# Attention scores in plain f32 on row tiles of TensorE, with maxima and exponentials on separate score tiles

### Which function is being tuned?

```python
x = _layernorm(features, ln_g, ln_b)
q_s = (x @ wq + bq)   # 8 heads of 16; k_s and v_s alike
q_p = (x @ wqp + bqp) # 8 heads of 12; k_p alike
logits_s = jnp.einsum('bhid,bhjd->bhij', q_s, k_s) * d ** (-0.5)
dot = jnp.einsum('bhipk,bhjpk->bhij', q_p, k_p)
pdist2 = qsq[..., :, None] + ksq[..., None, :] - 2.0 * dot
logits = logits_s - pdist2 * pscale[None, :, None, None]
attn = jax.nn.softmax(logits, axis=-1)
out_s = jnp.einsum('bhij,bhjd->bhid', attn, v_s)
```

### What was edited?

Q and k stay plain f32 with each head in its own 32 partitions (`qf`, `kf`); the split, `spread`, `qop` and `kop` are gone. A score matmul contracts over one head's 32 rows, so four heads lie in four row tiles of TensorE. A unit first makes the two heads of a pair for the maxima, then two heads of the other pair for the exponentials; the maximum is taken off by an additional f32r matmul of 4 rows for each (`lesser` by `mrow`). The spread matmuls and the copies of their results are gone; `scoresT(0)` and `scoresT(1)`, which stood at the start of a pass, are in `unit(0)` and `unit(1)`.

```diff
-    spread = sb("spread", [KP, 4, 4, KP], F32R)
...
-    qop = sb("qop", [KP, 2, 4, 2 * TP], F32R)
-    kop = sb("kop", [KP, 2, 4, 2 * TP], F32R)
+    qf = sb("qf", [KP, UN, 2, TP])
+    kf = sb("kf", [KP, UN, 2, TP])
+    lesser = sb("lesser", [KP, 2, HT], F32R)
+    mrow = sb("mrow", [KP, 2, TP], F32R)
...
+            def unit(n):
+
+                G, hs, ht = n // 2, n % 2, 1 - n % 2
+
+                if score and n == 0:
+                    pe.wait_ge(s_kf, b + 1)
+                if att and n == 0:
                     pe.wait_ge(s_q2, a + 1)
...
+                if score and att:
+                    w(pe, s_e, 4 * a + n)
+                elif score and n >= 2:
                     pe.wait_ge(s_m, 4 * b + n - 1)
...
+                if score:
+                    for t in range(2):
+                        for u in range(2):
+                            rows = slice(32 * (2 * hs + u), 32 * (2 * hs + u) + 32)
+                            ins = mm(ring[hs][0:HT, u, t * TP:t * TP + TP], qf[rows, i_ring(r, 2), G, half(t)],
+                                     kf[rows, i_ring(r, 2), G, :], start=True, stop=True)
+                    ins.then_inc(s_S, 1)
+                if att and n > 0 and score:
+                    pe.wait_ge(s_m, 4 * b + n)
+                elif att and n > 0:
+                    w(pe, s_e, 4 * a + n - 1)
                 if att:
...
+                    for t in range(2):
+                        for u in range(2):
+                            rows = slice(32 * (2 * ht + u), 32 * (2 * ht + u) + 32)
+                            mm(ring[ht][0:HT, u, t * TP:t * TP + TP], kf[rows, i_ring(r, 1), G, half(t)],
+                               qf[rows, i_ring(r, 1), G, :], start=(t == 0), stop=False, skip_group_check=True)
+                if att:
+                    for t in range(2):
+                        for u in range(2):
+                            rows = slice(32 * (2 * ht + u), 32 * (2 * ht + u) + 4)
+                            ins = mm(ring[ht][0:HT, u, t * TP:t * TP + TP], lesser[rows, G, :], mrow[rows, i_par(r, 1), :],
+                                     start=False, stop=True, skip_group_check=True)
+                    ins.then_inc(s_ST, 1)
...
-            if att:
-                scoresT(0)
-                scoresT(1)
             if tok:
                 convolution(i_par(r, 4), (3,))
...
+            if score or att:
+                unit(0)
             if tok:
                 convolution(i_par(r, 4), (4,)).then_inc(s_cv, 1)
-            if score:
-                scores(0)
...
-            if score:
-                scores(1)
+            if score or att:
+                unit(1)
...
-            if proj:
-                spread_q(0)
-                spread_q(1)
...
-            if proj:
-                spread_k(0)
-                spread_k(1)
...
-                V.tensor_copy(qop[MAX_ROW:KP, i_par(r, 2)].rearrange("p g (k c) -> p (g k) c", k=2),
-                              b6[MAX_ROW:KP, 0:TP].unsqueeze(1).to_broadcast([KP - MAX_ROW, HEADS, TP])).then_inc(s_q2, 1)
+                V.tensor_copy(mrow[:, i_par(r, 2), :], b6[:, 0:TP]).then_inc(s_q2, 1)
```

More of the change, by code:

```diff
@@ L41 @@
 SETUP = 8
[L42 to L50, removed]
+FILLS = 8
+PACK = {"columns": 12, "wq": 2 * KP, "wk": 2 * KP, "wv": KP, "wo": KP, "wr": NEXP, "ident": KP, "selm": KP, "cst": 7,
         "qcst": 64, "ps8": HEADS, "zwt": ZT}
@@ L176, in tower_tokens @@
     s_q = sem("s_q_psum")
[L177 to L182, removed]
+    s_qf = sem("s_q_copied")
     s_k = sem("s_k_psum")
@@ L185, in tower_tokens @@
     s_kk = sem("s_k_whole")
-    s_kh = sem("s_k_high")
-    s_kl = sem("s_k_low")
+    s_kf = sem("s_k_copied")
     s_v = sem("s_v_psum")
@@ L281, in _ @@
     def _(pool):
-        fills = ((gx[:, :, :, TOK:TP], 0.0), (yT[:, :, TOK:TP], 0.0), (mp[:, :, 0:MAX_ROW], 0.0), (mp[:, :, MAX_ROW:KP], 1.0), (va[:, :, :, :, DH:32], 1.0),
-                 (mhalf[:], -0.5), (mv[:], 1.0), (ones[:], 1.0 / E), (npix[:], 1.0 / NPIX),
-                 (spread[:].bitcast(F32), 0.0))
+        fills = ((gx[:, :, :, TOK:TP], 0.0), (yT[:, :, TOK:TP], 0.0), (mp[:], 0.0), (va[:, :, :, :, DH:32], 1.0),
+                 (mhalf[:], -0.5), (mv[:], 1.0), (ones[:], 1.0 / E), (npix[:], 1.0 / NPIX))
         assert len(fills) == FILLS
@@ L351, in body @@
             a, b, p, c = i + 1, i + 2, i + 3, i + 4
-            def scoresT(n):
-                G, t = n // 2, n % 2
-                if n == 0:
+            def unit(n):
[3 more added lines that the diff above has]
+                if att and n == 0:
                     pe.wait_ge(s_q2, a + 1)
-                if n < 2:
-                    pe.wait_ge(s_kc, 2 * p - 1 + n if not isinstance(p, int) else min(2 * p - 1 + n, 2 * NI))
-                elif score:
+                if score and att:
+                    w(pe, s_e, 4 * a + n)
+                elif score and n >= 2:
@@ L400, in convolution @@
                 return ins
-            def spread_q(n):
-                if n == 0:
-                    pe.wait_ge(s_ql, p + 1)
-                if score:
[L406 to L413, removed]
             def values(G):
@@ L437, in body @@
             if score:
-                w(pe, *((s_on, i + 1) if last else (s_ql, p)))
+                w(pe, *((s_on, i + 1) if last else (s_qf, p)))
                 for t in range(2):
@@ L456, in body @@
                 pe.wait_ge(s_xT, p + 1)
-                w(pe, *((s_ve, b + 1) if score else (s_ql, p)))
+                w(pe, *((s_ve, b + 1) if score else (s_qf, p)))
                 for G in range(2):
@@ L460, in body @@
                 ins.then_inc(s_q, 1)
-            if score:
-                scores(1)
+            if score or att:
+                unit(1)
             if proj:
-                w(pe, *((s_s, i + 1) if last else (s_kl, p)))
+                w(pe, *((s_s, i + 1) if last else (s_kf, p)))
                 for G in range(2):
@@ L491, in body @@
                 ins.then_inc(s_sb, 1)
-            if att:
-                scoresT(2)
+            if score or att:
+                unit(2)
             if proj:
@@ L501, in body @@
             if att:
-                scoresT(3)
-            if att:
                 pe.wait_ge(s_e, 4 * a + 2)
                 if proj:
-                    pe.wait_ge(s_ql, p + 1)
+                    pe.wait_ge(s_qf, p + 1)
                 elif score:
@@ L509, in body @@
                 values(0)
-            if score:
-                scores(2)
-                scores(3)
+            if score or att:
+                unit(3)
             if more:
@@ L525, in body @@
                 values(1)
+            if score:
+                pe.wait_ge(s_ms, b + 1)
+                w(pe, s_kf, p + 1 if proj else 0)
+                for t in range(2):
+                    ins = nc.tensor.transpose(b6[:, half(t)], mp[:, t, :], ident[0:HT, 0:HT])
+                ins.then_inc(s_mt, 1)
             if tok:
@@ L558, in exponentials @@
             def exponentials(n):
-                G, t = n // 2, n % 2
+                G, pair = n // 2, 1 - n % 2
                 act.wait_ge(s_ST, 4 * a + n + 1)
                 w(act, s_pv, 2 * a - 1 + G)
[L562 to L571, removed]
+                activation(pT[:, G, 2 * pair:2 * pair + 2],
+                           ring[pair][0:HT, :, 0:2 * TP].rearrange("p u (t c) -> p u t c", t=2), ACT.Exp).then_inc(s_e, 1)
             if last:
@@ L575, in body @@
             if att:
+                exponentials(0)
+            if proj:
+                act.wait_ge(s_q, p + 1)
+                for G in range(2):
+                    ins = activation(qf[:, i_ring(r, 3), G, :], b5[:, G * TP:G * TP + TP], ACT.Identity, bias=qbias[:, G:G + 1])
+                ins.then_inc(s_qf, 1)
+            if att:
                 exponentials(1)
             if proj:
[L578 to L582, removed]
                 act.wait_ge(s_k, p + 1)
@@ L596, in body @@
                 exponentials(2)
-                exponentials(3)
             if proj:
                 act.wait_ge(s_kk, p + 1)
[L600 to L603, removed]
+                activation(kf[:, i_ring(r, 3)], b6[:, 0:2 * TP].rearrange("p (g c) -> p g c", g=2), ACT.Copy).then_inc(s_kf, 1)
+            if att:
+                exponentials(3)
             if att:
@@ L610, in body @@
                 activation(xT[:, i_par(r, 4), :], b7[:, 0:TP], ACT.Copy).then_inc(s_xT, 1)
-            if proj:
-                operand(kop, s_rk, s_kc, 0)
-                operand(kop, s_rk, s_kc, 1)
         pipeline(act, body)
@@ L657, in _ @@
                         ALU.add)
[L661 to L667, removed]
         for G in range(2):
-            for low in range(2):
-                at = 2 * 4 * KP + MAX_ROW + HEADS * low + 4 * G
-                ins = V.tensor_copy(flat[:, at:at + 3 * (KP + 1) + 1:KP + 1], ident[:, 29 + G:29 + G + 97:32])
+            V.tensor_copy(lesser[:, G, :], cst[:, 5 + G:6 + G].to_broadcast([KP, HT]))
```

(46 more changed lines are left out.)

### What did one profiled run look like?

How to read it: one execution, slowest core, us unless ns; L and a number is a source line. 1 busy time by engine, 2 the same in 40 slices (tenths; PEclk the granted TensorE clock), 3 DMA queues, 4 the chain that set the end, 5 groups by cost and what they waited for, 6 DMA issues and landing times. The chain is left out here.

```text
span 1324.5 us, 28283 instructions
## 1 busy us (share of the span) xinstructions
PE 1048.5 (79%) x9013; PEld 910.0 (69%) x9013; DVE 955.1 (72%) x3126; ACT 645.4 (49%) x1281; POOL 431.5 (33%) x563
## 2 busy tenths in 40 slices
PE   5999999999999999999999999997011387767700
PEld 4888888888888888888888888885011366645500
DVE  4788888888888888888888888875477543343125
ACT  0566666666666665666666666663000143322207
POOL 3322232222323223222232322300000267777755
PEclk8999999999999999999999999997555598888955
DMA  4001011010110101101011000000710023333346
GB/s 147 1 8 32 6 29 29 7 31 6 30 29 6 31 6 29 29 6 31 6 30 29 6 9 7 10 7 10 238 43 0 16 52 54 53 66 54 39 113 240
DMA packets 55298, 52.09 MB, mean 39 GB/s; under 512 B 18783, under 2 KB 50464, under 8 KB 55000
## 3 DMA queue, kind: packets, MB, share of 16 engines
q1 hardware_dynamic: 43992, 43.17, 10.8%
q0 software_dynamic: 11264, 8.40, 4.8%
HBM read 35.58 MB, written 21.50 MB: 43 GB/s over the span
## 5 line engine op out<-in xcount | busy, mean ns | idle before, releaser
L311 POOL TENSOR_TENSOR rs<-ve,mhalf 85x4 f32<-85x4 f32 x68 | 68.2, 1003 | 669.3 <-DVE ve L689 669.3
L710 DVE TENSOR_REDUCE smax<-ring 85x4 f32<-85x676 f32 x256 | 207.5, 850 | 15.4 <-PE ring L383 13.5
L562 ACT ACTIVATE pT<-ring 85x680 f32<-85x680 f32 x256 | 187.3, 732 | 50.2 <-PE ring L368 48.4
L568 ACT ACTIVATE qop<-ring 128x680 fp32r<-128x680 f32 x128 | 94.0, 738 | 126.4 <-PE ring L392 125.2
L368 PE MATMUL ring<-qop,kop 128*85 128x170 f32 x1024 | 133.2, 263 | 3.6 <-DVE qop L791 1.6
L399 PE MATMUL bank<-gx,tokpack 128*128 128x170 f32 x640 | 131.6, 321 | 1.7 <-ACT stat L594 1.7
L383 PE MATMUL ring<-kop,qop 128*85 128x170 f32 x1024 | 132.5, 261 | 0.1
L301 POOL TENSOR_TENSOR gx<-xz,tokpack 128x169 f32<-128x169 f32 x256 | 124.9, 518 | 0.0
L791 DVE CAST qop<-bank 32x1360 fp32r<-32x1360 f32 x64 | 101.1, 1580 | 29.4 <-PE bank L537 29.4
L368 PEld LDWEIGHTS ring<-qop,kop 128*85 128x85 f32 x1024 | 104.2, 156 | 17.9 <-ACT kop L568 12.8
L383 PEld LDWEIGHTS ring<-kop,qop 128*85 128x85 f32 x1024 | 103.7, 153 | 17.3 <-issue 16.9
(11 more groups left out here) (211 smaller groups left out, 2335.5 us busy)
## 6 DMA issues: line engine op xcount, KB each, us to landing
xz<-in_xz SPq DMA_DIRECT2D x64, 182.5 KB, 2.6
acc_rows<-h_rows SPq DMA_DIRECT2D x1, 5408.0 KB, 21.6
fin<-acc_rows SPq DMA_DIRECT2D x7, 768.0 KB, 5.6
out_tokens<-fout SPq DMA_DIRECT2D x7, 768.0 KB, 3.4
w<-in_W SPq DMA_DIRECT2D x16, 256.0 KB, 3.1
h_rows<-h SPq DMA_DIRECT2D x64, 42.5 KB
h_rows<-h SPq DMA_DIRECT2D x64, 42.0 KB
tokpack<-in_tokpack SPq DMA_DIRECT2D x1, 1165.0 KB, 7.6
```

What stands on the lines that cost most here:

```text
L562: activation(pT[:, G, :, t, :].rearrange("p (u g) c -> p u g c", u=2), ring[n % 2][0:HT, :, 0:2 * TP].rearrange("p u (g c) -> p u g c", g= ...
L568: activation(to[:, i_par(r, 3), 2 * n:2 * n + 2, :], ring[n % 2][:, :, 0:2 * TP], ACT.Copy).then_inc(copied, 1)
L710: V.tensor_reduce(mx[:, t, 4 * G:4 * G + 4].rearrange("p (u g) -> p u g", u=2), ring[n % 2][0:HT, :, 0:2 * TP].rearrange("p u (g c) -> p u ...
```

### What were the times without the change?

| | before |
|---|---|
| time, median of 3 runs | 1328.6 us |
| profiled execution | 1326.12 us, span 1324.5 us |
| PE (TensorE matmul) busy | 1048.5 us, 79% of the span |
| DVE (VectorE) busy | 955.1 us, 72% |
| ACT (ScalarE) busy | 645.4 us, 49% |
| POOL (GpSimd) busy | 431.5 us, 33% |
| mean granted TensorE clock | 0.899 of full |

### What happened to the run time?

Change in run time: -0.67%.

The changed kernel takes 1318.75 us (median of 6 runs, 1310.75 to 1325.04) where the kernel before takes 1327.9 us (6 runs): a ratio of 0.9933 with a 95% interval of 0.9914 to 0.9952. It is faster by 9 us; 88 us were forecast. The profiled execution took 1325.04 us with a span of 1323.1 us, the longest of the six; the one of before 1326.12 us. PE is busy 1008.8 us, DVE 855.7 us, ACT 477.3 us, POOL 428.8 us; the mean granted clock is 0.878.

The account below looks back on a forecast made before the run. TensorE, busy 288.90 of 300 us, was taken to bound the loop over the images. Its work falling 2.1 us, less 0.7 us of new waits, gave 1.4 us an image, 64 times, 90 us less: 1240 us, range 1175 to 1310.

Parts of the forecast that it names:

- new waits: At the start of a pass and in the units, for exponentials and maxima: 0.7 us an image added.
- The score matmuls: On TensorE, 32 plain f32 and 16 short f32r matmuls added: 5.4 us an image, or some 3.8 with more overlap.
- scores and spread: Removed from TensorE: 2.9 us of spread matmuls and some 3.6 us of f32r score matmuls, together 6.5 us an image.
- the strongest way to a slower kernel: Row tiles on TensorE do not overlap: 5.2 us more an image, about 1660 us; chance of slower 0.13.
- The 1.21 us that the forecast read for eight score records: Time on TensorE of eight old f32r score matmuls, claimed as up to 1.21 us, used to price the 32 removed.
- the sum was cut for pipelining: The 32 removed f32r score matmuls on TensorE were put at some 3.6 us an image with the pipelining.
- TensorE's work as a whole: TensorE's work in the loop over images falls by 1.1 to 2.7 us an image; 2.1 us taken.
- The experts' part: The part of the kernel outside the loop over the images; claimed to stay as it is.

### Why the prediction of 1240 us was wrong

The forecast was a gain of 88 us: TensorE bounds the loop over the images; its work falls by 2.1 us a pass, new waits cost 0.7 us, and 1.4 us times 64 are left. The measured gain is 9 us. The kernel takes 1318.75 us where it took 1327.9. The main cause is on TensorE itself: the new score units save 2.26 us a pass, but the work beside them takes 1.9 us more, 0.7 of it new waits and 1.2 of it next to changes between the whole array and its tiles, which the forecast put at nothing. On top, half-clock stretches take back 14 us.

**The score matmuls: right.** By the starts of TensorE's records, scores and spread took 6.22 us a pass before (6.5 were forecast) and the new score units take 3.96 us. That is 2.26 us less, where 2.1 were taken. Row tiles do overlap: eight f32 score matmuls start in 0.56 us where 0.26 us each in turn would be 2.1 us. So the strongest way to a slower kernel, row tiles that do not overlap, did not come. The 1.21 us that the forecast read for eight score records stood in the half-clock stretch of before; at full clock the same group takes 0.91 us. It did little harm, since the sum was cut for pipelining.

**TensorE's work as a whole: the step that failed.** The forecast took 2.1 us of TensorE's work as gone and put 0.7 us of new waits against it. What TensorE does beside scores and spread, waits included, took 7.52 us a pass before and takes 9.41 us after: 1.9 us more, not 0.7. So the pass fell by 0.37 us and not by 1.4. Laying the ordinary passes of the two traces side by side shows where the 1.9 us stand:

- 0.64 us lie ahead of the wait for VectorE's normalised attention output `o`, and 0.1 us more than before around the turning of the maxima and the wait for VectorE's `h`. These are the new waits, and 0.7 us was the right size for them.
- 1.2 us lie next to a change of TensorE between the whole array and row or column tiles. The forecast priced the row tiles themselves and put this at nothing. The same four records of work take longer when tiles stand next to them. First the kernel before, where whole-array matmuls follow:

```profile
395.54 0.74 PE L459 MATMUL bank<-xT,pack 128*128 128x170 f32 x4
396.00 0.60 PE L383 MATMUL ring<-kop,qop 128*85 128x170 f32 x4
...
398.11 0.77 PE L498 MATMUL bank<-ksq,selk 128*128 128x170 f32 x4
398.60 0.59 PE L368 MATMUL ring<-qop,kop 128*85 128x170 f32 x4
```

Then the changed kernel, where row tiles follow the first group, and the second has row tiles behind it and column tiles ahead:

```profile
512.97 0.74 PE L426 MATMUL bank<-xT,pack 128*128 128x170 f32 x4
...
513.63 0.15 PEld L358 LDWEIGHTS ring<-kf,qf 32*85 32x85 f32 x2 [0.19 <-issue]
513.64 0.38 PE L358 MATMUL ring<-kf,qf 32*85 32x170 f32 x2
...
516.94 0.85 PE L465 MATMUL bank<-ksq,selk 128*128 128x170 f32 x4
...
517.71 0.45 PEld L390 LDWEIGHTS bank<-pT,va 85*32 85x32 f32 x16 [0.19 <-issue]
517.71 0.79 PE L390 MATMUL bank<-pT,va 85*32 85x170 f32 x16
```

The first group takes 0.46 us before and 0.67 us after, the second 0.49 and 0.77 us. The weight loads (PEld) of the tiles start after 0.19 us in which they waited for nothing that the profile shows ("issue"). Five such places, 0.91 us together, take the same time within 0.01 us in the changed kernel and in all six kernels of the experiments, however the waits moved; so waits for another engine are unlikely to explain them. A pass of before goes 4 times between the whole array, row tiles and column tiles, a pass of the changed kernel 11 times. TensorE's work thus fell by 2.26 - 1.2, about 1.0 us, where 2.1 were taken. That the change of tiles itself costs this time is read from these rows; no run took the changes away.

**Which waits bound the pass.** The waits were of the forecast size, but they can be moved away, and that is worth more than the change itself. The loop is bounded not by TensorE alone but by a chain that goes back and forth between TensorE and VectorE. Two places of it are shown, by kernels that moved work and removed none:

- VectorE makes a cast and a copy of 16 numbers a row between the last maxima and their turning. In the new order they fall beside GpSimd's multiplications and take 579 and 446 ns in the mean, where they took 156 and 170 ns. With GpSimd held back until the maxima are turned they took 171 and 179 ns, and the kernel 1275.87 us: 43 us less than the changed kernel, the mean pass at full clock going from 13.37 to 12.83 us. The traces show what makes them long. In all 51 passes from 100 to 800 us of the changed kernel the cast ended 0.03 us, and the copy 0.04 us, after the end of one of GpSimd's multiplications, each of which takes about 0.5 us. In 39 passes the cast ended behind the multiplication that ran when it started, and took about 0.35 us; in the other 12, the passes with the image statistics, two more went by first, and it took 1.36 us. The product for `lg` in the kernel before ended 0.03 to 0.05 us after such an end in all 51 passes: in 38 it started shortly before that end and took about 0.2 us, in 13 it took about 1.0 us. The reduction from PSUM took 0.85 us beside GpSimd and alone. The Trainium skill, on the page "SBUF — State Buffer", section "Who interferes with whom", says that VectorE's copies in a mode with two ports, and its instructions with two SBUF inputs, share ports with GpSimd, and that the later of the two is fully blocked. The traces agree: each of these operations ended only just behind a multiplication. In which mode the cast and the copy run, no run shows.
- The scores that stood at the start of a pass used to fill TensorE while VectorE normalised the attention output. Without them TensorE waits for it. With the first unit moved there the same work took 1284.0 us, 35 us less than the changed kernel. With the turning of the weighted values moved ahead of the wait for the last LayerNorm's output, and nothing else, it took 1279.95 us. Matmuls put into the gap for nothing, 0.7 us a pass of them, lengthened the pass by 0.15 us only.

The gains do not add: both moves on TensorE together took 1279.98 us. With them TensorE's idle time is down from 11.17 to 5.16 of 140 us, near the 4.89 of before, and the pass is 12.87 us, where the forecast was 13.74 - 1.4, about 12.3 us. With the idle time as before, TensorE's work is what is left: the score units take 2.4 us less than scores and spread took, and the work beside them takes 1.5 us more, most of it at the same places next to a change of tiles. Both moves together with GpSimd held back was not tried.

**The clock: left out of the forecast.** The profiled run of the changed kernel has five half-clock stretches of 6.8 us in the steady passes, before one of 3.4 us. A pass that meets one takes 16.2 us where it would take 13.1: 3.1 us each, 15.5 us together against 1.3 us before. TensorE had idled just ahead of a stretch: at 492 to 495 us it waited 0.76, 0.44 and 0.51 us. But at 385 to 388 us it waited 0.75, 0.43 and 0.51 us in the same way, and the clock stayed full. The six runs of this kernel spread over 14 us, the shortest at a mean clock of 0.890 and the two longest at 0.877 and 0.878. Of the five kernels that shortened the pass, four had no such stretch between 60 and 830 us in their profiled run and one had one. The filler matmuls brought five down to two and no gain. That idle time starts the stretches is possible and not shown.

**The experts' part: nearly right.** Its code stays as it is, but the time from the last turned maxima to the end grew by 6.4 us, from 414.7 to 421.1 us, and it lies between 419 and 422 us in all six kernels of the experiments. The last turned maxima are written 7.8 us earlier (902.04 against 909.79 us), and the first instruction of the experts on VectorE starts only 3.0 us earlier (932.57 against 935.57 us). The half clock begins at 887 us where it began at 910 us before. Why this stretch is longer stays open.

**The sum.** In the two profiled runs the span fell by 1.4 us where 90 were forecast. Of the 89 us between, the pass at full clock explains 66 (1.03 us, 64 times), the half-clock stretches 14 and the time behind the last maxima 6; the last 2 or so lie in the first and last passes. The median time fell by 9 us, because the profiled run of the changed kernel is its slowest, 6 us above the median.

### What carries over to other kernels?

When an engine loses work in a software pipeline, look up what that work was hiding: for each thing removed, read which engine's result arrives behind it, and put something else ahead of that wait. Where new matmuls use tiles of the array, price what stands next to them too: count how often a pass goes between the whole array and tiles, and read from a trace that has such a change how much longer the neighbouring records take; here it was 1.2 us of a pass. A reordering also moves small operations of VectorE into or out of GpSimd's time; compare the mean of the same small instruction before and after, since what lies on the loop's chain is paid in every pass. Count the work saved on the busiest engine as a bound of the gain, and walk once around the loop for the gain itself.

### What was not expected of the hardware?

- A VectorE cast of 85 x 16 numbers took 0.16 us alone and 0.33 to 1.37 us beside GpSimd's multiplications of 128 x 169, and ended 0.03 us after the end of one of them in each of 51 passes; with two of the three small operations left out, the next instruction was long instead (160 to 417 ns).
- Four row tiles of 32 rows over two pairs of PSUM banks started eight plain f32 matmuls of 170 columns in 0.56 us, about 3.7 times as fast as one after another.
- Four records of whole-array matmuls took 0.46 us, to the start of what follows, ahead of other whole-array matmuls and 0.67 us ahead of row tiles; TensorE counted as busy in both.
- The clock fell to half five times for 6.8 us in the steady passes of the changed kernel, whose waits of TensorE from 100 to 800 us were 0.8 us at the longest, and once for 3.4 us before, where single waits reached 1.1 us. What starts a stretch stays open.
